# A decoder layer's cross stage: the sum of the query softmax taken in two steps, on POOL and on VectorE

### What does this kernel compute?

```python
# x: 16 sequences x 64 tokens x 512; ctx: the same shape
x = layernorm(x + attn(x))            # 32 heads of 128, 4-bit weights
x = layernorm(x + xattn(x, ctx, ctx)) # the cross stage
x = layernorm(x + ffn(x))             # ternary weights, 512 -> 2048 -> 512

def _L0_xattn_ref(q, k, v, Wq, Wk, Wv, Wo, bo, g):   # b = 16, q: (b, 64, 512)
    DIM, HEADS, DIM_HEAD = 64, 8, 64
    HIDDEN, SCALE = 512, DIM_HEAD ** (-0.5)
    qh = jnp.einsum('bcn,oc->bon', q, Wq).reshape(b, HEADS, DIM_HEAD, -1)
    kh = jnp.einsum('bcn,oc->bon', k, Wk).reshape(b, HEADS, DIM_HEAD, -1)
    vh = jnp.einsum('bcn,oc->bon', v, Wv).reshape(b, HEADS, DIM_HEAD, -1)
    qh = jax.nn.softmax(qh, axis=-2) * SCALE     # over the 64 of a head
    kh = jax.nn.softmax(kh, axis=-1)
    context = jnp.einsum('bhdn,bhen->bhde', kh, vh)
    out = jnp.einsum('bhde,bhdn->bhen', context, qh).reshape(b, HIDDEN, -1)
    out = jnp.einsum('bcn,oc->bon', out, Wo) + bo[None, :, None]
    norm = jnp.maximum(jnp.sqrt(jnp.sum(out * out, axis=1, keepdims=True)), 1e-12)
    return out / norm * g * np.sqrt(DIM)
```

### Which lines change?

In each slot POOL adds columns 0 to 31 of every head's exponentials to columns 32 to 63 and writes the 128x256 result to a new buffer, q_half. VectorE then sums 32 values per head from q_half, where it summed 64 from p_q. In POOL's program the new addition is the first operation of a slot, ahead of the multiplication for the slot before. A new semaphore, q_halved, carries POOL's completion to VectorE, and POOL waits for VectorE's previous sum before it overwrites q_half. The multiplication and everything behind it are the same.

```diff
--- before.py
+++ after.py
@@ -864,6 +864,7 @@
         q_max = sb("q_max", [P, XH], F32)
         q_sum = sb("q_sum", [P, XH], F32)
         q_rcp = sb("q_rcp", [P, XH], F32)
+        q_half = sb("q_half", [P, XH, XD // 2], F32)
         g_t = sb("g_t", [P, XH * XD], F32)
         m_sb = sb("m_sb", [P, 2, NT, XD], F32)
         o_sb = sb("o_sb", [P, D], F32)
@@ -889,7 +890,7 @@
 
         names = ("x_in", "c_in", "xr_in", "x_split", "c_split", "x_hi_done", "c_hi_done",
                  "k_logits", "q_logits", "k_turned", "q_turned", "g_done", "m_done", "o_done", "ss_done", "rb_done",
-                 "k_maxed", "k_biased", "q_maxed", "q_shifted", "q_summed", "q_inverted", "m_scaled", "r_k_done",
+                 "k_maxed", "k_biased", "q_maxed", "q_shifted", "q_halved", "q_summed", "q_inverted", "m_scaled", "r_k_done",
                  "k_exped", "q_exped", "kt_copied", "qt_copied", "g_copied", "squared", "q_normed", "ss_copied",
                  "rn_done", "attended", "residual", "chain", "rstd_done", "y_done", "half8_set", "c_scaled",
                  "rn_raw", "tables_in", "ternary_in", "fold_in", "folded", "u_done")
@@ -1086,10 +1087,9 @@
                     dve.wait_ge(m["folded"], 1)
                     nc.vector.tensor_scalar(u[:], nb[:], float(XD) ** -0.5, None, ALU.mult).then_inc(m["u_done"], 1)
                 if live(n, 1, ALL):
-                    dve.wait_ge(m["q_exped"], n)
+                    dve.wait_ge(m["q_halved"], n)
                     reached(dve, m["q_inverted"], n - 1)
-                    nc.vector.tensor_reduce(q_sum[:], p_q[:, (s - 1) % NQ, :].rearrange("p (h d) -> p h d", h=XH),
-                                            AX.X, ALU.add).then_inc(m["q_summed"], 1)
+                    nc.vector.tensor_reduce(q_sum[:], q_half[:], AX.X, ALU.add).then_inc(m["q_summed"], 1)
                 if t == 2 and live(n, NT, ALL):
                     seq = 2 * i + b
                     reached(dve, m["m_scaled"], seq - 1)
@@ -1208,11 +1208,12 @@
         def _(pool):
             pool.wait_ge(m["half8_set"], 1)
 
-            def split(i, b, normed):
+            def split(i, b, normed, halved):
 
 
                 rows, other = slice(b * XD, (b + 1) * XD), slice((1 - b) * XD, (2 - b) * XD)
                 reached(pool, m["q_normed"], normed)
+                reached(pool, m["q_halved"], halved)
                 pool.wait_ge(m["c_hi_done"], 2 * i + b + 1)
                 nc.gpsimd.tensor_tensor(cs[other, b, :], c_raw[rows, :], cs[rows, b, :],
                                         ALU.subtract).then_inc(m["c_split"], 1)
@@ -1223,15 +1224,21 @@
                 pool.wait_ge(m["x_split"], 2 * i + b + 1)
 
             def slot(i, s, n):
+                if live(n, 1, ALL):
+                    pool.wait_ge(m["q_exped"], n)
+                    reached(pool, m["q_summed"], n - 1)
+                    p3 = p_q[:, (s - 1) % NQ, :].rearrange("p (h d) -> p h d", h=XH)
+                    nc.gpsimd.tensor_tensor(q_half[:], p3[:, :, 0:XD // 2], p3[:, :, XD // 2:XD],
+                                            ALU.add).then_inc(m["q_halved"], 1)
                 if live(n, 2, ALL):
                     pool.wait_ge(m["q_inverted"], n - 1)
                     p3 = p_q[:, (s - 2) % NQ, :].rearrange("p (h d) -> p h d", h=XH)
                     nc.gpsimd.tensor_tensor(p3, p3, q_rcp[:, :, None].to_broadcast([P, XH, XD]),
                                             ALU.mult).then_inc(m["q_normed"], 1)
                 if s == 1 and live(n, 0, ALL):
-                    split(i, 1, n - 1)
+                    split(i, 1, n - 1, n)
                 if s == 6 and live(n, 0, ALL - SLOTS):
-                    split(i + 1, 0, n - 1)
+                    split(i + 1, 0, n - 1, n)
                 if s == 2 and live(n, 2 * SLOTS, ALL):
                     pool.wait_ge(m["attended"], i - 1)
                     pool.wait_ge(m["xr_in"], 16 * (i - 1))
@@ -1246,7 +1253,7 @@
                     nc.gpsimd.tensor_tensor(rstd[:], veps[:], keep["neg_half"][:], ALU.pow
                                             ).then_inc(m["rstd_done"], 1)
 
-            split(0, 0, 0)
+            split(0, 0, 0, 0)
             schedule(pool, slot)
```

### What does the profiler show before the change?

How to read it: one execution, slowest core, us unless ns; L and a number is a source line. 1 busy time by engine, 2 the same in 40 slices (tenths; PEclk the granted TensorE clock), 3 DMA queues, 4 the chain that set the end, 5 groups by cost and what they waited for, 6 DMA issues and landing times. The chain is left out here.

```text
span 1058.2 us, 24456 instructions
## 1 busy us (share of the span) xinstructions
PE 953.3 (90%) x9131; PEld 622.7 (59%) x9131; DVE 811.8 (77%) x1486; ACT 497.2 (47%) x1332; POOL 372.4 (35%) x356
## 2 busy tenths in 40 slices
PE   1489999999999999999999679988998977999997
PEld 0366666776777777777676345555555544444443
DVE  5678887789889999999999568898888854444434
ACT  1456555333433343343343268887787753421320
POOL 0578887222222222222222134555554540000000
PEclk9989999999999999999999969999999997999999
DMA  9680000233343232322322131201222100001001
GB/s 353 251 338 2 2 2 22 72 99 123 101 140 112 76 114 67 122 84 69 111 86 72 59 102 60 59 19 68 69 69 69 46 11 1 1 1 40 1 1 40
DMA packets 42661, 82.87 MB, mean 78 GB/s; under 512 B 5600, under 2 KB 14176, under 8 KB 42432
## 3 DMA queue, kind: packets, MB, share of 16 engines
q1 hardware_dynamic: 41072, 80.48, 22.5%
q10 hardware_dynamic: 1488, 1.02, 0.4%
HBM read 70.99 MB, written 10.49 MB: 77 GB/s over the span
## 5 line engine op out<-in xcount | busy, mean ns | idle before, releaser
L470 PE MATMUL pj<-keep_xt_hi,keep_weights 128*128 128x128 f16 x2560 | 234.3, 221 | 9.9 <-DVE by_sin L660 7.2
L470 PE MATMUL pj<-keep_xt_lo,keep_weights 128*128 128x128 f16 x1280 | 224.7, 220 | 0.0
L470 PEld LDWEIGHTS pj<-keep_xt_hi,keep_weights 128*128 128x128 f16 x2560 | 197.7, 98 | 35.7 <-issue 16.5
L767 ACT ACTIVATE probs<-probs,neg_max 128x64 f32<-128x64 f32 x256 | 85.9, 336 | 214.1 <-DVE neg_max L675 214.1
L812 POOL TENSOR_TENSOR rot<-by_cos,by_sin 128x640 f32<-128x640 f32 x64 | 98.6, 1541 | 214.4 <-DVE by_sin L660 214.4
L544 PE MATMUL oacc<-keep_weights,c_hi 128*128 128x512 f16 x512 | 153.5, 382 | 2.5 <-DVE c_lo L692 2.5
L470 PEld LDWEIGHTS pj<-keep_xt_lo,keep_weights 128*128 128x128 f16 x1280 | 126.2, 99 | 0.0
L660 DVE TENSOR_TENSOR by_sin<-pj,keep_sin 64x640 f32<-64x640 f32 x128 | 105.2, 822 | 1.7
L1229 POOL TENSOR_TENSOR p_q<-p_q,q_rcp 128x512 f32<-128x512 f32 x64 | 66.7, 1042 | 99.2 <-DVE q_rcp L1071 97.4
L544 PE MATMUL oacc<-keep_weights,c_lo 128*128 128x512 f16 x256 | 97.5, 381 | 0.0
L544 PEld LDWEIGHTS oacc<-keep_weights,c_hi 128*128 128x128 f16 x512 | 46.7, 98 | 50.2 <-DVE c_lo L692 3.1
(11 more groups left out here) (217 smaller groups left out, 2335.0 us busy)
## 6 DMA issues: line engine op xcount, KB each, us to landing
ffn_in<-in_ffn_w SPq DMA_DIRECT2D x96, 256.0 KB, 3.2
keep_weights<-in_w_int SPq DMA_DIRECT2D x32, 640.0 KB, 16.6
ternary_scratch<-q_out SPq DMA_DIRECT2D x48, 128.0 KB, 1.7
keep_ffn_q<-ternary_scratch SPq DMA_DIRECT2D x24, 256.0 KB, 4.1
keep_weights<-in_x_rows SPq DMA_DIRECT2D x1, 2048.0 KB, 11.3
x_res<-in_x_rows SPq DMA_DIRECT2D x8, 256.0 KB, 2.7
x_scratch<-keep_x_out SPq DMA_DIRECT2D x8, 256.0 KB, 2.1
ffn_in<-in_c_rows SPq DMA_DIRECT2D x8, 256.0 KB, 2.8
```

The lines of the kernel that those rows point to most:

```text
L470: last = nc.tensor.matmul(pj[:, at:at + HD], w[:, g, k, at:at + HD], xs[:, k * P:(k + 1) * P], start=(k == 0 and part == 0), stop=(k == KT ...
L767: last = nc.scalar.activation(probs[:, cols], probs[:, cols], ACT.Exp, bias=neg_max[:, h:h + 1], accum_out=psum_row[:, h:h + 1])
```

### How fast was the old version?

| | before |
|---|---|
| median time | 1059.38 us (1058.94 to 1062.31, 3 runs) |
| time of the profiled execution | 1059.99 us |
| span of the profiled execution | 1058.2 us |
| PE busy | 953.3 us (90%) |
| DVE busy | 811.8 us (77%) |
| ACT busy | 497.2 us (47%) |
| POOL busy | 372.4 us (35%) |

### Faster or slower?

Change in run time: +0.64%.

The kernel with the change took 1068.35 us (median of 5 runs, 1066.53 to 1069.99), the kernel before 1061.21 us (median of 5, 1058.94 to 1062.81). The ratio is 1.0064, with a 95% interval of 1.0051 to 1.0076: slower by 0.6%. The span of the profiled execution went from 1058.2 to 1065.8 us. In busy time VectorE fell from 811.8 to 800.0 us and POOL rose from 372.4 to 417.5 us.

The account below looks back on a forecast made before the run. It took VectorE as working almost without a gap in the cross stage, with TensorE and ScalarE limiting some slots. 0.3 + 0.5 - 0.4 = about 0.4 us for seven tiles, up to 2 us for the first: 1055.0 us, range 1047 to 1060.5.

Parts of the forecast that it names:

- The place: Slots 6 and 7: POOL's 0.61 us addition behind the split delays the end of VectorE's sum, costing 0.4 us per tile.
- the gain: Steady tiles: slots 4 to 7 give back 0.3 us, slots 0 and 1, bound by VectorE, 2 x 0.255 us.
- slots 2 and 3 would give nothing: From slot 2 to slot 4 TensorE works without a pause, so VectorE's saving becomes a longer wait.
- a gap of 0.33 us: Slots 4 to 7: the only gap before ScalarE's exponentials, so those slots give back about 0.3 us, not 1.
- The 2 us forecast for tile 0: First tile of the cross stage, without powers or ob: saves up to 8 x 0.255 = 2 us.
- The alternative that was named: POOL's addition exceeds 0.61 us or the wait spreads to reciprocals and transposes: some 0.5 us lost per tile, 1062 us; slower 0.10.

### Why was the prediction wrong?

The prediction said 1055.0 us with a range of 1047 to 1060.5 and gave slower by over 0.3% a chance of 0.10. The change made the kernel slower by 0.64%, 1068.35 us against 1061.21.

**The cause.** A tile has eight slots. In the last one, slot 7, POOL is late: it has just split the next rows into fp16 parts and still has its product (the multiplication of the exponentials by the inverted sums) to do, and what POOL does from there on sets the end of the slot. The change puts an addition of about 0.72 us ahead of that product and another behind it, and slot 7 grows from 4.03 to 5.05 us, almost all of the 1.16 us that a steady tile loses. In both kernels the split ends 29.2 us after the start of the tile (29.18 and 29.19); from there to the start of the next tile it was 1.86 us and became 3.01 us. Without the additions of slots 7 and 0, and with the other 48 in place, the kernel took 1060.79 us, 0.9999 of before (0.9986 to 1.0012), and a tile 31.08 us (31.04 before). The additional POOL work as such costs nothing that can be measured; the loss comes from these two places.

**The place was foreseen, the size was not.** The prediction said that the addition stands behind the split in slot 7 and charged 0.4 us per tile for it: 0.6 us of later start of VectorE's sum, less what the shorter sum saves. This is the term that turned a small gain into a loss: it measured 1.16 us per tile, 1.02 us of it in slot 7. The later start was nearly right, since VectorE's sum waited 0.68 us. The addition took 0.72 us there and not the 0.61 us that was read from a product of the same size; that product has a broadcast factor, the addition reads two full operands (which of the differences between the two counts was not tested). What was missing altogether is what comes behind the sum. Two of VectorE's operations follow it in slot 7: the rn_wide copy, which spreads the normalisation factors of the output over its columns, and the x2_rows operation, which writes the normalised rows. In steady tiles each of them, when a POOL operation was running as it began, ended 0.27 to 0.29 us after that operation. So the end of POOL's product sets the end of the copy, whenever VectorE's sum was done, and the shorter sum gives nothing back. The copy was held behind the delayed product (0.92 us instead of 0.82) and x2_rows behind the second addition (0.95 us instead of 0.54). With only the addition of slot 7 removed, slot 7 fell from 5.05 to 4.31 us, about the length of that addition; with the one of slot 0 removed too, to 3.91 us, and x2_rows to 0.53 us. With VectorE waiting for no addition and summing all 64 columns, but all additions executed, slot 7 still took 4.54 us.

**The step that failed first is the gain.** The prediction held that slots 2 and 3 would give nothing, which was right (4.01 and 5.71 us became 4.02 and 5.70), that slots 4 to 7 would give back 0.3 us beside the cost in slot 7, and slots 0 and 1 twice 0.255 us, being bound by VectorE. None of it came. Slots 0 and 1 together took 6.47 us before and after, slots 4 and 5 together 6.89 us. VectorE had no idle time in slots 0 and 1 before, but in slot 1 ScalarE's queue is just as full (slot 0 became 0.16 us shorter and slot 1 0.16 us longer): ScalarE works from the fp16 conversions over a copy to the exponential e_k without a gap, TensorE's matmul for the next logits kl waits for e_k, and VectorE with its shorter sum waited 0.47 us for kl. In slot 5 it waited 0.58 us for TensorE, which had waited for ScalarE. The prediction drew its 0.3 us from a gap of 0.33 us before ScalarE's exponential, which it took for the only one in slots 4 to 7; slot 4 has another, of 0.84 us, in the same stretch of the trace, and neither gave anything back. With VectorE summing only 32 of the 64 columns and nothing put on POOL, which leaves half of the sum out, the kernel took 1060.58 us, 0.9997 of before (0.9985 to 1.0009), and a tile 31.07 us. The saving of 64 times 0.26 us was worth nothing in a steady tile, so any cost of the addition had to show as a loss.

**The first tile.** The 2 us forecast for tile 0 were 0.56 us (26.15 against 26.71 us), and the change did not earn them. (The stage begins at 614.70 us, not at about 623.) Slot 2 fell by 0.92 us because it ran at TensorE's higher clock for the most part. The granted clock was 0.50 (the lower level, 1.2 GHz) up to 625 us and 1.00 (2.4 GHz) from 626 us before, and 0.50 up to 624 us and 1.00 from 625 us after; TensorE was busy without a pause from 620 us until then in both. This slot starts at 622.39 us before, so that most of it ran at the lower level, and at 624.75 us after, since the stage began 2.36 us later; its eight gm matmuls took 1.12 us before and 0.66 us after. Of the rest, slots 3 to 5 fell only from 2.77 to 2.62 us each, 0.15 us of the 0.26 saved, and slots 6 and 7 gave 0.16 and 0.66 us back. Without slot 2 the first tile is 0.36 us longer.

**The alternative that was named.** The prediction's slower case, 1062 us, had two conditions. The first, an addition longer than 0.61 us, was met (0.72 us). The second, that the wait spreads to the reciprocals and transposes, was not: slot 0 after the long slot 7 was 0.16 us shorter. The loss came in slot 7 itself, and it was 1.16 us per tile, not the 0.5 us named there.

**Why the two operations grew.** x2_rows, a tensor_scalar operation, took 0.54, 0.95 or 1.26 us by what POOL did beside it, POOL's product took 1.23 instead of 1.04 us when it began under the copy, and VectorE's reductions kept 0.68 us beside POOL's product. The Trainium skill, "SBUF — State Buffer", section "Who interferes with whom", states that VectorE's second port pair is shared with GpSimd under an exclusive lock, that copies and tensor_scalar operations in a two-port mode take it, that a tensor_reduce on trn2 never does, and that whichever comes second is fully blocked. The traces agree with it in which operations grow and in the order; that VectorE ran these two in such a mode is not shown by them. The held operation was not held in full: it ended 0.27 to 0.29 us after POOL's, and alone it takes 0.42 (the copy) or 0.54 us (x2_rows). "Perfetto Trace Analysis", section "Optimizing Scalar/DVE Operations", of the Trainium skill warns that moving work between these two engines might not help for that reason; here the addition took work from a reduction, which had kept its 0.68 us beside POOL, and pushed other work into a collision.

### What carries over to other kernels?

An engine without idle time is not thereby the one that sets the pace. Where two queues are full side by side, ask for each stretch whether the next release comes from the other one; a kernel that only leaves the work out gives the ceiling of a change before anything is built to move that work (here a ratio of 0.9997, 0.9985 to 1.0009, where the forecast was about 0.996). When work goes to a half idle POOL, look at the slot in which its queue is fullest, and at which VectorE copies and tensor_scalar operations will then lie over it: their extra time shows as duration, not as a wait.

### What did the runs show of the hardware that was not expected?

- A VectorE operation held by POOL shows no idle time: the rn_wide copy was 0.42 us alone, 0.82 us before, 0.92 us with the change and 1.12 us with the sum halved. In the last three, in the tile around 764 us, it ended 0.28 to 0.29 us after POOL's product.
- It works both ways: POOL's addition, 0.72 us as a rule, took 0.87 to 0.91 us when it began while VectorE's copy was running.
- A POOL addition of 128x256 with two full operands took 0.73 us where nothing held it, a product of 128x256 with a broadcast factor 0.61 us; at 128x512 the residual's addition took 1.27 us and the product 1.04 us.
